# Scores of two attentions as two-part fp32r products on two halves of the array

## The chip, the core and the metric

The kernel runs on one core of one Trainium2 chip. The metric is the device time of one execution, in microseconds (us), as the median over runs. A core has TensorE (PE, with its weight loads shown as PEld), VectorE (DVE), ScalarE (ACT), GpSimd (POOL) and SyncE (SP), which here issues nearly all transfers. The engines run their own instruction lists and meet at semaphores.

## The reference

A small language model tower on 2 x 1024 tokens of width 256: a token embedding, then two layers, each with an attention and a feed-forward part, both added to the residual after a layer norm. Cut to what the change touches:

```python
# layer 0: 16 heads of 16
scores = einsum('bhqd,bhkd->bhqk', q, k) * hs ** (-0.5)
p = softplus(scores); p = p * p * causal
attn = p / (sum(p, axis=-1, keepdims=True) + 1e-09)
out = einsum('bhqk,bhkd->bhqd', attn, v)
# layer 1: 16 heads of 16
score = einsum('bhnd,bhmd->bhnm', q, k) * scale
score = where(causal, score, -inf)
attn = softmax(score, axis=-1)
out = einsum('bhnm,bhmd->bhnd', attn, v)
```

Layer 0 ends in a mixture of 8 experts (two per token), layer 1 in a gelu MLP with binarised weights.

## The kernel before

The phases run one after another: embedding, and for each layer the QKV phase, the attention, the projection and the feed-forward part.

**Splitting q and k.** The scores need more precision than a bf16 product has. So `qkv_phase` splits q and k in three bf16 parts. For each of 16 units of a layer (batch entry, q or k, half of the features, half of the tokens) PE makes 128 x 512 values in one of two banks (L415), ScalarE writes the high part (L388), VectorE the rest, the middle and the low part (L368, L372, L374) into one of two buffers of `splits`, and SP stores the three parts in DRAM (`scratch`, L449). ScalarE may write a buffer again only when the store of two units before has landed (`qk_out`); PE may write a bank again when L368 has read it.

**Stacks.** `load_stack` (L479) reads, for a group of four heads, the parts back: 6 x 16 rows for q and 6 x 16 for k, so that one matmul over 96 rows sums the six products of parts that matter (`Q_PARTS`, `K_PARTS`). `stacks` holds three groups (`i`), q and k, four heads and 1024 tokens. There are 8 groups a layer (2 batch entries x 4).

**Scores.** The keys of a group are cut in strips of 128 against 512 queries (`STRIPS`, 12 of them, 8 on the diagonal with 512, 384, 256 or 128 columns), and the strips in 20 units (`UNITS`): two heads of a wide strip, or four heads of one with 256 or 128 columns. `pe_scores` (L512) makes the scores of a unit, each followed on the diagonal by a matmul of `identb` with a mask (L516), 128 rows and 128 columns, which adds -1e30 above the diagonal. `place` gives each head its bank and column.

**Layer 0, `softplus_attention`.** Per unit VectorE caps the scores (L674), ScalarE takes exp and ln (L661, L663), VectorE the maximum of score and result (L684), POOL the square (L699). PE multiplies by the values five units later (L536, four heads on four parts of 32 array columns) and transposes the sums (L551). Score banks are a ring of three pairs; PE waits for L684 of three units before.

**Layer 1, `softmax_attention`.** The row maxima of a group are made ahead of it: 48 matmuls of queries against up to 512 keys (L1271, `MAXES`), 32 of them with a mask (L1274), in a ring of three banks, each reduced by VectorE (L1337). All 48 of the first group come before anything else; those of the next group are dealt out among the first 14 of a group's 20 units. Then PE transposes the maxima (L1280), VectorE splits them in three bf16 parts (L1350 to L1357), and SP writes these as rows 96 to 98 of the q stack, against rows of ones in the k stack (L1378, a POOL memset at the start of the phase), so that the scores (99 rows) come with the maximum subtracted. ScalarE takes exp (L1320) of a unit out of one of two pairs of banks. The first scores of a group wait for the rows of maxima (`m_out`).

Of the kernel before, what the change touches and what calls it, by code (L numbers as in the profile page):

```python
# [14 lines left out]
P = 128  # L15
# [5 lines left out]
def lm_tower(nc, ids, W0, w1_tok, wqkv0, wproj0, bproj0, router_w, router_b, expert_w, expert_b,  # L21
# [5 lines left out]
    B = 2  # L27
# [11 lines left out]
    KR = 6 * HD  # L39
    Q_PARTS, K_PARTS = (0, 0, 0, 1, 1, 2), (0, 1, 2, 0, 1, 0)  # L40
# [12 lines left out]
    scratch = nc.dram_tensor("qk_parts", (2, 2, 3, B * D, T), BF16, kind="Internal").ap()  # L53
# [3 lines left out]
    with ExitStack() as ctx:  # L57
# [268 lines left out]
        def ln_tensor(pe, n, xn, banks=(0, 1, 2, 3)):  # L326
# [10 lines left out]
        qk_ps, qk_hi, qk_r, qk_mid, qk_lo, v_ps, v_done, res_bias = (  # L337
            sem(n) for n in ("qk_ps", "qk_hi", "qk_r", "qk_mid", "qk_lo", "v_ps", "v_done", "res_bias"))
# [4 lines left out]
        def qkv_phase(layer, v_all, stacks):  # L343
            with ExitStack() as scope:
                xn = sb(f"xn{layer}", [P, TB, D], scope=scope)
                xT = sb(f"xT{layer}", [P, B, KC, T], scope=scope)
                splits = sb(f"splits{layer}", [P, 2, 3, 512], BF16, scope=scope)
                rest = sb(f"rest{layer}", [P, 2, 512], scope=scope)
# [11 lines left out]
                def _(dve):  # L360
                    for b in range(B):
                        ln_vector(dve, n0 + b, b, xn, known=(layer == 1))
                    with dve.Fori(0, B) as b:
                        m = b + m0
                        for u in range(NF):

                            dve.wait_ge(qk_hi, 1 + NF * m + u + 1)
                            nc.vector.scalar_tensor_tensor(rest[:, u % 2, :], ps[:, 4 + u % 2, :], factor(u),  # L368
                                                           splits[:, u % 2, 0, :], ALU.mult,
                                                           ALU.subtract).then_inc(qk_r, 1)  # L370
                            dve.wait_ge(qk_r, 1 + NF * m + u + 1)
                            nc.vector.tensor_copy(splits[:, u % 2, 1, :], rest[:, u % 2, :]).then_inc(qk_mid, 1)  # L372
                            dve.wait_ge(qk_mid, 1 + NF * m + u + 1)
                            nc.vector.tensor_tensor(splits[:, u % 2, 2, :], rest[:, u % 2, :], splits[:, u % 2, 1, :],  # L374
                                                    ALU.subtract).then_inc(qk_lo, 1)
# [30 lines left out]
                def _(pe):  # L406
                    def qk(b):
                        m = m0 + b
                        pe.wait_ge(xT_done, 1 + 4 * (n0 + b + 1))
                        for u in range(NF):  # L410
                            qk, f, c = u // 4, u // 2 % 2, u % 2

                            pe.wait_ge(qk_r, 1 + max(NF * m + u - 1, 0))
# [28 lines left out]
                def _(sp):  # L442
                    for b in range(B):
                        m = m0 + b
                        for u in range(NF):
# [4 lines left out]
                                         splits[:, u % 2, :, :]).then_inc(qk_out[u % 2], 16)  # L450
# [3 lines left out]

                            load_stack(sp, layer, 0, 0, stacks)

                if layer == 0:
# [16 lines left out]
        def load_stack(sp, layer, it, i, stacks):  # L474

            for qk, parts in ((0, Q_PARTS), (1, K_PARTS)):
                for r, part in enumerate(parts):
                    src = scratch[layer, qk, part, bass.ds(it * CW, CW), :]
                    sp.dma_start(stacks[r * HD:(r + 1) * HD, i, qk, :, :],  # L479
# [1111 lines left out]
```

## Time and profile before

| | us |
|---|---|
| median of 3 runs | 1288.48 |
| lowest, highest | 1286.76, 1295.07 |
| profiled execution | 1293.02 |
| its span | 1291.3 |
| mean granted TensorE clock in it | 0.843 of full |

| engine | busy us | share |
|---|---|---|
| PE | 1026.4 | 79% |
| DVE | 849.6 | 66% |
| ACT | 643.1 | 50% |
| POOL | 429.9 | 33% |

The span is that of the profiled execution from its first to its last instruction; what lies around it makes up the rest of its time. Busy shares are means over phases with different limits, so they say little by themselves. Times in rows of the timeline are counted from the start of the span. A matmul's end in the profile is modelled, and matmuls overlap in the pipeline, so the distance from one start to the next is what tells the cost of one. A matmul with fp32 operands is recorded as more than one record where it takes more than one pass.

### The profile page before, as it was taken

The numbers are of one execution on the slowest core, as the hardware profiler recorded it, in microseconds if no ns is written. First come the engines' busy times: TensorE is split into PE (matmuls) and PEld (weight loads), VectorE is DVE, ScalarE is ACT, GpSimd is POOL, SyncE is SP. The second block draws the span as 40 slices with busy tenths as digits, with TensorE's granted clock in tenths as the row PEclk, the third lists the DMA queues.
The fourth block names the chain that finished last, engine by engine and source line by source line (L and its number), as shares of the span: only waits on it lengthen the run. The fifth ranks groups of instructions, "written<-read, shape, count | busy, mean of one in ns | idle before, by whom it ended". The sixth has DMA issues, their size and how long they took to land. (4 is left out here: it accounts for less than half of the span.)

```text
span 1291.3 us, 17706 instructions
## 1 busy us (share of the span) xinstructions
PE 1026.4 (79%) x5617; PEld 523.1 (41%) x5617; DVE 849.6 (66%) x1561; ACT 643.1 (50%) x866; POOL 429.9 (33%) x337
## 2 busy tenths in 40 slices
PE   4877777776777776859999908788888988888999
PEld 4734321221222221734555505433343343336798
DVE  5384799998999997663444475577776666607422
ACT  2523788887888886212222203205544555563642
POOL 5230577776777776104445300130000000002100
PEclk9978667676666766858999959959999999998999
DMA  7026730330230000242222143661233330000000
GB/s 259 27 74 146 123 50 1 50 50 12 39 49 0 0 1 1 84 181 61 67 69 66 46 142 113 146 84 21 31 50 52 51 49 3 2 1 1 5 29 33
DMA packets 46748, 73.13 MB, mean 57 GB/s; under 512 B 8208, under 2 KB 28944, under 8 KB 46416
## 3 DMA queue, kind: packets, MB, share of 16 engines
q1 hardware_dynamic: 41648, 57.71, 21.4%
q0 software_dynamic: 5024, 14.42, 3.7%
q8 instruction: 45, 0.74, 0.3%
q14 instruction: 31, 0.25, 0.1%
HBM read 49.99 MB, written 21.89 MB: 56 GB/s over the span
## 5 line engine op out<-in xcount | busy, mean ns | idle before, releaser
L512 PE MATMUL ps<-stacks 96*128 96x512 bf16 (+7 forms) x768 | 242.6, 390 | 104.5 <-DVE soft_probs L684 94.0
L699 POOL TENSOR_TENSOR soft_probs<-soft_probs 128x1024 f32<-128x1024 f32 (+2 forms) x160 | 274.5, 1722 | 94.0 <-DVE soft_probs L684 93.8
L1337 DVE TENSOR_REDUCE mx<-ps 128x1 f32<-128x512 f32 (+3 forms) x384 | 186.3, 550 | 68.9 <-PE ps L1274 54.8
L1320 ACT ACTIVATE probs<-ps 128x1024 f32<-128x1024 f32 (+2 forms) x160 | 147.4, 937 | 153.1 <-PE ps L516 89.4
L512 PEld LDWEIGHTS ps<-stacks 96*128 96x128 bf16 (+1 forms) x768 | 75.2, 108 | 286.6 <-DVE soft_probs L684 189.1
L684 DVE TENSOR_TENSOR soft_probs<-ps,soft 128x1024 f32<-128x1024 f32 (+2 forms) x160 | 178.0, 1112 | 18.3 <-ACT soft L663 16.9
L674 DVE TENSOR_SCALAR soft<-ps 128x1024 f32<-128x1024 f32 (+2 forms) x160 | 177.3, 1109 | 11.6 <-PE ps L516 7.5
L661 ACT ACTIVATE soft<-soft 128x1024 f32<-128x1024 f32 (+2 forms) x160 | 154.8, 967 | 53.4 <-DVE soft L674 50.7
L663 ACT ACTIVATE soft<-soft 128x1024 f32<-128x1024 f32 (+2 forms) x160 | 155.4, 972 | 5.1
L1271 PE MATMUL ps<-stacks 96*128 96x512 bf16 (+3 forms) x384 | 113.8, 356 | 20.0 <-DVE mx L1337 17.0
L536 PE MATMUL ps<-soft_probs,vg 128*32 128x512 f32 (+3 forms) x768 | 121.4, 717 | 10.2 <-POOL soft_probs L699 5.1
L516 PE MATMUL ps<-mask_kq,identb 128*128 128x128 bf16 x512 | 115.6, 251 | 0.0
L536 PE MATMUL ps<-probs,vg 128*32 128x512 f32 (+3 forms) x768 | 81.7, 501 | 2.6 <-issue 2.6
L1030 DVE TENSOR_SCALAR gc<-ps 128x512 f32<-128x512 f32 x39 | 27.0, 692 | 86.3 <-ACT sig L1087 86.3
L490 POOL COPY vg<-v_attn 128x512 f32<-128x512 f32 (+1 forms) x16 | 9.6, 609 | 217.2 <-PE ps L536 217.1
L1161 PE MATMUL ps<-ew,sx 128*128 x156 | 81.0, 643 | 0.0
L415 PE MATMUL ps<-xT,wqkv_sb 128*128 128x512 f32 x128 | 65.2, 662 | 17.1 <-DVE rest L368 15.7
L1087 ACT ACTIVATE sig<-ps 128x256 f32<-128x256 f32 x39 | 14.9, 383 | 118.3 <-PE ps L1161 118.3
L1271 PEld LDWEIGHTS ps<-stacks 96*128 96x128 bf16 x384 | 37.1, 100 | 72.7 <-DVE mx L1337 58.0
L926 POOL DMA_INDIRECT y_rows<-ffn_xn,sidx x39 | 38.4, 985 | 78.2 <-DVE ffn_xn L1045 78.2
L1274 PE MATMUL ps<-mask_qk,identb 128*128 128x128 bf16 x256 | 57.9, 233 | 0.0
L516 PEld LDWEIGHTS ps<-mask_kq,identb 128*128 128x128 bf16 x512 | 57.1, 112 | 0.5
(196 smaller groups left out, 1395.7 us busy)
## 6 DMA issues: line engine op xcount, KB each, us to landing
stacks<-qk_parts SPq DMA_DIRECT2D x192, 128.0 KB, 6.0
qk_parts<-splits SPq DMA_DIRECT2D x32, 384.0 KB, 2.5
ew<-in_expert_w SPq DMA_DIRECT2D x8, 768.0 KB, 8.5
ffn_xT<-y_rows SPq DMA_DIRECT2D x16, 256.0 KB, 4.9
raw_w<-in_w SPq DMA_DIRECT2D x2, 1024.0 KB, 7.2
x_rows<-ffn_xn SPq DMA_DIRECT2D x2, 1024.0 KB, 5.6
out<-h SPq DMA_DIRECT2D x16, 128.0 KB, 1.7
wqkv_sb<-in_wqkv SPq DMA_DIRECT2D x2, 768.0 KB, 13.3
```

The costliest lines, as they stand in the source:

```text
L512: last = nc.tensor.matmul(ps[:, first_bank + bank, col:col + cols], stack[0:rows_, 1, j, i * P:(i + 1) * P], stack[0:rows_, 0, j, q0:q0 + ...
L516: last = nc.tensor.matmul(ps[:, first_bank + bank, col:col + P], identb[:], mask_kq[:], start=False, stop=True)
L536: last = nc.tensor.matmul(ps[32 * j:32 * j + 32, bank, 512 - cols:512], vg[:, i, j, :], prob(u)[:, half, col:col + cols], start=(i == 0), ...
L661: nc.scalar.activation(x, x, ACT.Exp).then_inc(e_done, 1)
L663: nc.scalar.activation(x, x, ACT.Ln, bias=1.0).then_inc(ln_done, 1)
L674: nc.vector.tensor_scalar(filled(soft[:, ring(i, s)], s), sc(i, s), CAP, None, ALU.min).then_inc(cap_done, 1)
L684: nc.vector.tensor_tensor(pr, sc(i, v), x, ALU.max).then_inc(mx_done, 1)
L699: nc.gpsimd.tensor_tensor(pr, pr, pr, ALU.mult).then_inc(sq_done, 1)
L1161: last = nc.tensor.matmul(ps[:, s % 2, :], sx[:, s % 2, k, :], ew[:, bass.ds(e, 1), k * 512:(k + 1) * 512], start=False, stop=(k == KC - 1))
L1271: scores = nc.tensor.matmul(ps[:, bank, 0:keys], stacks[0:KR, i, 0, j, t * P:(t + 1) * P], stacks[0:KR, i, 1, j, k0:k0 + keys], start=True ...
L1320: nc.scalar.activation(filled(probs[:, s % NP], s), filled(ps[:, 2 * (s % 2):2 * (s % 2) + 2, :], s), ACT.Exp).then_inc(p_done, 1)
L1337: nc.vector.reduce_max(dst, ps[:, MAX_BANKS[w % 3], 0:keys], AX.X).then_inc(am_done, 1)
```

## The change

- q and k are split in two parts of 32 bits (float32r, fp32 as TensorE reads it in one pass): ScalarE writes the high part, one VectorE operation the rest. The operations of L372 and L374 go. A store carries two parts of 4 bytes instead of three of 2 bytes.
- Three products of parts are summed instead of six: 48 rows (3 x 16) instead of 96, and 50 instead of 99 with the maxima, which also have two parts.
- Even heads of a group lie on partitions 0 to 63 of `stacks`, odd heads on 64 to 127, so `stacks` holds two heads side by side where it held four one behind the other. `load_stack` keeps 12 transfers of 128 KB (6 parts x 2 halves of the partitions).
- `pe_scores` issues the two heads of a pair one after the other, in different banks, and then their two masks. `MAXES` alternates between the halves too, but each of its matmuls is followed by its own mask.
- The memset of ones moves from the softmax attention to the QKV phase of layer 1, as two memsets of 32 partitions, and the first stack load there waits for them.
- The maxima go out in four transfers instead of three, after two VectorE operations instead of four.
- PE's wait in the QKV phase is for the one split operation instead of the first of three: the same operation of VectorE.

The diff, cut to its core:

```diff
-    KR = 6 * HD
-    Q_PARTS, K_PARTS = (0, 0, 0, 1, 1, 2), (0, 1, 2, 0, 1, 0)
+    KR = 3 * HD
+    Q_PARTS, K_PARTS = (0, 1, 0), (0, 0, 1)
...
-                            nc.vector.scalar_tensor_tensor(rest[:, u % 2, :], ps[:, 4 + u % 2, :], factor(u),
-                                                           splits[:, u % 2, 0, :], ALU.mult,
-                                                           ALU.subtract).then_inc(qk_r, 1)
-                            dve.wait_ge(qk_r, 1 + NF * m + u + 1)
-                            nc.vector.tensor_copy(splits[:, u % 2, 1, :], rest[:, u % 2, :]).then_inc(qk_mid, 1)
-                            dve.wait_ge(qk_mid, 1 + NF * m + u + 1)
-                            nc.vector.tensor_tensor(splits[:, u % 2, 2, :], rest[:, u % 2, :], splits[:, u % 2, 1, :],
-                                                    ALU.subtract).then_inc(qk_lo, 1)
+                            nc.vector.scalar_tensor_tensor(splits[:, u % 2, 1, :], ps[:, 4 + u % 2, :], factor(u),
+                                                           splits[:, u % 2, 0, :].bitcast(F32), ALU.mult,
+                                                           ALU.subtract).then_inc(qk_lo, 1)
...
                         if b == 0:
-
+                            if layer == 1:
+                                sp.wait_ge(ones_done, 1 + 2)
                             load_stack(sp, layer, 0, 0, stacks)
...
+                        for h2 in range(2):
+                            nc.gpsimd.memset(stacks[64 * h2 + 32:64 * h2 + 64, :, 1, :, :].bitcast(F32),
+                                             1.0).then_inc(ones_done, 1)
...
+                    src = scratch[layer, qk, part, bass.ds(it * CW, CW), :].rearrange("(j h d) t -> h d j t", h=2, d=HD)
+                    for h2 in range(2):
+                        sp.dma_start(stacks[64 * h2 + r * HD:64 * h2 + (r + 1) * HD, i, qk, :, :].bitcast(F32),
+                                     src[h2]).then_inc(stack_in[layer][i], 16)
...
-            for j in heads:
-                bank, col = place(u, j)
-                last = nc.tensor.matmul(ps[:, first_bank + bank, col:col + cols],
-                                        stack[0:rows_, 1, j, i * P:(i + 1) * P], stack[0:rows_, 0, j, q0:q0 + cols],
-                                        start=True, stop=not diag)
-                if diag:
+            for pair in (heads[n:n + 2] for n in range(0, len(heads), 2)):
+                for j in pair:
+                    bank, col = place(u, j)
+                    r0 = 64 * (j % 2)
+                    last = nc.tensor.matmul(ps[:, first_bank + bank, col:col + cols],
+                                            stack[r0:r0 + rows_, 1, j // 2, i * P:(i + 1) * P],
+                                            stack[r0:r0 + rows_, 0, j // 2, q0:q0 + cols], start=True, stop=not diag)
+                for j in pair if diag else ():
+                    bank, col = place(u, j)
                     last = nc.tensor.matmul(ps[:, first_bank + bank, col:col + P], identb[:], mask_kq[:],
                                             start=False, stop=True)
...
+                            bank, r0 = MAX_BANKS[w % 3], 64 * h2
                             diag = k0 + keys == (t + 1) * P
...
+                            scores = nc.tensor.matmul(ps[:, bank, 0:keys],
+                                                      stacks[r0:r0 + KR, i, 0, jj, t * P:(t + 1) * P],
+                                                      stacks[r0:r0 + KR, i, 1, jj, k0:k0 + keys],
+                                                      start=True, stop=not diag)
                             if diag:
                                 scores = nc.tensor.matmul(ps[:, bank, keys - P:keys], identb[:], mask_qk[:],
                                                           start=False, stop=True)
...
-                            pe_scores(2 * (s % 2), s, stacks[:, i], KR + 3).then_inc(sb_ps, 1)
+                            pe_scores(2 * (s % 2), s, stacks[:, i], KR + 2).then_inc(sb_ps, 1)
...
-                stacks = sb(f"stacks{layer}", [P, 3, 2, 4, T], BF16, scope=scope)
+                stacks = sb(f"stacks{layer}", [P, 3, 2, 2, T], F32R, scope=scope)
```

## Rows read from the trace of the kernel before

**Rows 1.** The page's 40 slices of 32 us: granted TensorE clock, in tenths.

```profile
PEclk9978667676666766858999959959999999998999
```

**Rows 2.** Busy time of each engine in stretches: PE, PEld, DVE, ACT, POOL, clock, DMA.

```profile
192.00:224.00 32.00, 23.51 (x132) 7.06 (x132) 29.85 (x34) 27.02 (x30) 22.58 (x15) 0.71 0.00 1
...
832.00:864.00 32.00, 24.56 (x96) 9.71 (x94) 24.11 (x53) 2.89 (x6) 14.96 (x6) 0.61 0.79 112
...
928.00:960.00 32.00, 28.41 (x231) 12.26 (x231) 21.37 (x50) 16.99 (x20) 0.61 (x1) 1.00 0.36 51
```

**Rows 3.** Waits in 880:1110, softmax: who, for whom, us in total, times, longest.

```profile
ACT probs L1320 <- PE ps L512: 53.1, 43, 2.8
...
PEld ps L1271 <- DVE mx L1337: 37.0, 87, 1.3
```

**Rows 4.** Waits in 160:500, softplus.

```profile
PEld ps L512 <- DVE soft_probs L684: 172.7, 118, 2.2
```

**Rows 5.** Timeline of PE, softmax: transposes of the maxima (start, duration, instruction).

```profile
894.89 0.29 PE L1280 MATMUL ps<-ident,mx 128*32 128x128 f32 x1
...
932.40 0.28 PE L1280 MATMUL ps<-ident,mx 128*32 128x128 f32 x1
```

**Rows 6.** Timeline of PE, softmax, clock 1.00: scores, masks, values.

```profile
934.54 0.22 PE L516 MATMUL ps<-mask_kq,identb 128*128 128x128 bf16 x1
934.60 0.38 PE L512 MATMUL ps<-stacks 99*128 99x512 bf16 x1
934.82 0.22 PE L516 MATMUL ps<-mask_kq,identb 128*128 128x128 bf16 x1
934.97 1.07 PE L536 MATMUL ps<-probs,vg 128*32 128x512 f32 x8
935.97 0.39 PE L512 MATMUL ps<-stacks 99*128 99x512 bf16 x1
```

**Rows 7.** Timeline of PE in the expert stage, clock 1.00.

```profile
647.84 0.38 PE L1150 MATMUL ps<-ident,ffn_xn 128*128 128x128 f32 x2
648.16 0.28 PE L1179 MATMUL ps<-eb,ones 3*128 x1
648.37 1.13 PE L1182 MATMUL ps<-ew,sa 128*128 x4
649.43 0.39 PE L1158 MATMUL ps<-eb,ones 3*128 x1
649.74 1.99 PE L1161 MATMUL ps<-ew,sx 128*128 x4
651.57 0.38 PE L1171 MATMUL ps<-ident,a_sb 128*128 128x128 f32 x2
```

**Rows 8.** MLP's fp32r products, grouped by form: count, busy us, mean ns.

```profile
L792 PE MATMUL ps<-w2T,hT 128*128 128x256 f32 x384 | 46.5, 282 | 0.0
L792 PEld LDWEIGHTS ps<-w2T,hT 128*128 128x128 f32 x384 | 46.5, 188 | 0.3
```

**Rows 9.** Timeline of VectorE: reduces of the first 48 maxima.

```profile
836.30 22.94 DVE L1337 TENSOR_REDUCE mx<-ps 128x1 f32<-128x128 f32 x48 [5.05 <-PE ps L1274]
```

**Rows 10.** Timeline of PE, softplus, at half clock.

```profile
257.51 1.06 PE L512 MATMUL ps<-stacks 96*128 96x512 bf16 x2
258.50 0.64 PE L536 MATMUL ps<-soft_probs,vg 128*32 128x128 f32 x8
```

**Rows 11.** Timeline of ScalarE and of VectorE, QKV phase of layer 1.

```profile
786.11 0.60 ACT L388 ACTIVATE splits<-ps 128x512 bf16<-128x512 f32 x1 [3.16 <-DMA qk_parts<-splits]
...
791.23 0.60 ACT L388 ACTIVATE splits<-ps 128x512 bf16<-128x512 f32 x1 [2.75 <-DMA qk_parts<-splits]
...
786.74 0.69 DVE L368 SCALAR_TENSOR_TENSOR rest<-ps,splits 128x512 f32<-128x512 f32 x1 [1.47 <-ACT splits L388]
787.47 0.43 DVE L372 CAST splits<-rest 128x512 bf16<-128x512 f32 x1
787.93 0.69 DVE L374 TENSOR_TENSOR splits<-rest,splits 128x512 bf16<-128x512 f32 x1
```

## What I predicted, and how it is worked out

> **What bounds the kernel now.** I read the page's slices first, for the TensorE clock: nearly all nines from slice 28 on (from 872 us), six to seven tenths in slices 5 to 16 (129 to 516 us) [rows 1]. Stages have different limits, so I then cut the span into stretches of 32 us [rows 2]. In the softplus attention (136 to 515 us) VectorE is busy 29.9 of 32 us at a granted clock of 0.71: VectorE is the bound. In the softmax attention (864 to 1158 us) PE is busy 28.4 of 32 us at clock 1.00, VectorE 21.4 and ScalarE 17.0: PE is the bound. The waits confirm both: in the softmax stage ScalarE waits 53 us for score matmuls (and about as long for the masks behind them), and PE's weight loads wait 37 us for the reduce_max results that free the three maxima banks [rows 3]; in the softplus stage PE's loads wait 173 us for VectorE [rows 4]. One softmax group takes 37.5 us, read from the transpose of the maxima, of which there is one per group [rows 5].
>
> **What a matmul and a switch cost.** At clock 1.00 a score of 512 columns starts 0.22 us before its mask, and a mask of 128 columns 0.06 us before the next score [rows 6]. A score with 96 or 99 rows and a mask with 128 rows follow each other without a gap. It is different where an instruction uses another part of the array. The mask ahead of the values, which use 32 array columns per head, takes 0.15 us instead of 0.06: 0.09 us lost. Its values are four heads on four column parts at once, four passes of 512 columns, 0.86 us of streaming, and the next score starts after 1.00: 0.14 more. The best model for row parts are the bias matmuls of the expert stage, with 3 rows [rows 7]. Two records of 128 fp32 columns (two passes of 0.055 us each, so 0.11 a record) take 0.22; from L1150 to L1179 it is 0.32: 0.10 lost. L1179 streams 256 columns (0.11) and takes 0.21: 0.10 lost. L1158 streams 512 (0.22) and takes 0.31: 0.09 lost. So each switch between the 3-row form and the full array costs 0.10 us. L1161 is four records of 0.43, 1.72, and takes 1.83: another 0.11 lost, because after a switch the 32-bit weights are not loaded ahead. L1182 shows both (0.86 of work in 1.06). In the MLP, fp32r weights of 128 columns and matmuls of 256 columns take 46.5 us for 384 of each, 0.12 a pair, so such a load needs about 0.11 us even in a good stream [rows 8].
>
> The new scores have 48 or 50 rows on rows 0 to 63 or 64 to 127, the masks keep all 128 rows. I take 0.10 for each switch between them. The bounds are 0 (the 96-row scores beside 128-row masks) and 0.15 (the mask ahead of the values); the 3-row rows are nearest, as they too are a row part of the array between full-array matmuls. The Trainium skill, TensorEngine Tiling (Array Packing), Key Properties, says that changing the tiling mode drains TensorE, while changing the tile inside one mode does not. It speaks against this change: by that rule each of the switches counted below costs its drain, without it none does; the bias matmuls of this trace agree with the rule.
>
> **The change in one softmax group, PE.** A group has 12 strips, 18432 score columns in 48 matmuls, 48 maxima matmuls of also 18432 columns, and 64 masks.
> - Scores: 24 pairs, two heads at once: half of 18432 columns at 0.22 per 512: -4.0 us. Maxima: only the 16 matmuls without a mask can pair up (8 pairs x 0.22): -1.8 us. The other 32 each have their own mask between them.
> - Switches: written out in order, the list of a group goes from half to full array 48 times (16 score pairs with masks, 32 maxima) and back 40 times (the other 8 times the values come next, which paid for a switch before too). 88 x 0.10 = +8.8 us.
> - Weights not loaded ahead: 40 x 0.11 = +4.4; 11 entries from the values x 0.07 (0.10 + 0.11 instead of the 0.14 of now) = +0.8.
> - The second head of a pair starts one load later: 32 pairs x 0.11 = +3.5.
> - Sum: +11.7 us on 37.5. The Trainium skill, TensorE: Matmul & The Clock Gate, Part 3, lets row tiles start 4 ns apart; an estimate by that page has 3.4 us less in each group and a total some 24 us lower. No row here shows row tiles side by side.
>
> PE idles 4.2 us of such a group now (3.6 of 32, [rows 2]). If more work on PE swallows all of it, the group grows by 7.5; if none, by 11.7. Which wait goes is undecided, so I take the middle, +9.6. Seven groups carry the maxima of the next: +67 us. The last has none: -4.0, 29 switches +2.9, loads 13 x 0.11 + 10 x 0.07 + 24 x 0.11 = +4.8, together +3.7; ScalarE covers part of it: +2 (0 to 4).
>
> **The 48 maxima ahead of the first group.** They take 22.9 us now, bound by VectorE's reduces [rows 9], at granted clock 0.61 in that stretch [rows 2]. At half clock 512 columns take 0.43, and two scores followed by values take 0.99, so a switch costs 0.13 [rows 10]. PE then needs 18432 columns less 8 x 512 (12.0) + 32 masks (3.5) + 64 switches (8.3) + 32 + 8 loads (4.4) = 28 us; at full clock about 19. Between the two: +3, and 0 to +6 as bounds. The maxima's own parts go from four VectorE operations to two (-0.5) and from three DMAs to four, on a queue with nothing behind them that is urgent: 0. The wait in front of the next group's first scores counts 64 instead of 48, and the DMAs go out five units earlier, so only the first group sees it.
>
> **QKV phases.** VectorE's three operations per unit become one. Two units share a cycle: the store of u must land before ScalarE writes the buffer for u+2. The cycle is 5.12 us (786.11 to 791.23), of which the two operations removed take 1.19 (787.43 to 788.62) and the store 2.61 [rows 11]. The store grows from 384 to 512 KB; if its time were all bytes it would grow by 0.87, if none, by 0. So 0.3 to 1.2 is saved per cycle; I take 0.75. PE's floor (eight records of 0.43, 3.4 us) isn't reached. Six such cycles per layer, two layers: -9 us (-3 to -14). The POOL memset of ones moves into the QKV phase of layer 1, where POOL does nothing else; the first stack load waits for it, and comes only after eight units of 2.6 us, some 20 us. Were the memset longer than that, it would hold the stores of the second batch, which queue behind the load on SP. Stack loads keep number (12) and bytes: 0.
>
> **Softplus attention.** The same pairs and switches add some 4 us of PE per group of 46, beside VectorE, which is the bound; PE idles for VectorE far longer than that [rows 4]. ScalarE and POOL work as before. 0 us; bounds -3 (the few us in which VectorE waits for scores) and +10, if PE at half clock comes late in the 128- and 256-column units.
>
> **Sum.** The profiled execution took 1293.0 us (span 1291.3 and 1.7 around it): 1293.0 + 67 + 2 + 3 - 9 + 0 = 1356. It lies 4.5 us above the median of the runs, 1288.5, so I predict 1352, slower by 5%. Its own range is 1325 to 1390 (switches 0.07 to 0.13).
>
> **Rivals.**
> - *No switch cost* (faster). If 64-row halves and the full array may follow each other as 96 rows and 128 do in [rows 6], a pair costs its two loads (0.22) and the masks load ahead: scores 24 x 0.22 = 5.3 instead of 7.9 and maxima -1.8: -4.4 us a group. 7 x -4.4 - 2.6 - 9 = -42: 1246. It decides below 0.06 us a switch, loads included (42 us over 7 x 88 + 29 + 64 = 709 switches). For it: no gap beside the 96-row scores. Against it: every 3-row matmul loses 0.10 on both sides.
> - *The clock falls too.* Clock 1.00 holds in the softmax stage, where PE has few gaps; in the softplus stage, where PE waits between units, it is 0.71, and in the stretch of the first maxima, where PE waits for VectorE, 0.61 [rows 2]. The new stage has a gap at each switch. Columns then take twice as long: 21.9 us of columns in a group (scores 3.9, maxima 6.0, masks 3.4, values 7.7, transposes 0.9) become 43.8 and 88 switches add 2.6: 71.5 instead of 47. At 0.71, six tenths of the time at half clock, a group takes 1 / (0.4/47 + 0.6/71.5) = 59: +12 x 7 = +84: 1436. Against it: PE will wait for no other engine there.
> - *The halves don't run at once.* Then the -4.0 and -1.8 go, and so does the +3.5: +2.3 x 8: 1370, inside the forecast's range; without switch costs it is about no change (1280 to 1295).
>
> **How the numbers follow.** Forecast, its range and the serial halves: 0.42. Clock falls, 1390 to 1500: 0.25. No switch cost: 0.18. Something between (switches at half their price, 1276 to 1325): 0.15, two thirds of it slower by over 1%. About 1% is what a measurement of this kernel can tell from no change. Faster 0.18, same 0.08, slower 0.74. The range 1260 to 1450 leaves out about 0.1 on each side: the better part of the no-cost case and the deeper falls of the clock.
>
> **What would show it.** In the softmax stage: start-to-start of score to mask 0.32 and mask to score 0.27 or more at full clock, where now 0.22 and 0.06; a group of about 47 us; PE's waits for VectorE gone and ScalarE's for PE longer; clock 1.00. In the QKV phases a cycle of 4.4 us. In the softplus stage a group of 46 us as now. It is wrong if masks follow scores without a gap, or if the two heads' scores start further apart than 0.11 us, or if the granted clock in the softmax stage is well below 1.

## The result, and the profile of the changed kernel

| | before | after |
|---|---|---|
| median of the runs, us | 1287.62 (1285.44 to 1295.07, 4 runs) | 1467.57 (1461.07 to 1474.34, 4 runs) |
| ratio, 95% interval | 1 | 1.139 (1.133 to 1.145) |
| profiled execution: time and span, us | 1293.0, 1291.3 | 1474.3, 1472.6 |
| granted clock over the span | 0.843 | 0.704 |

The change costs 14%, where 5% was forecast, and the time lies above the predicted range. Medians here and below hold all runs of a kernel; ratios leave out a run that is over 1.5% above the fastest of its kernel. The page's slices of the changed kernel (36.8 us each) answer to [rows 1]. From slice 25 to 37, the softmax attention, nearly all nines have become fives, sixes and sevens.

```profile
PE   5787787887788785999917889999999999999799
...
PEclk9897555555555585999967955756556566577899
```

The same stretches as in [rows 2], and 200 us from the first half of the softmax stage (columns: PE, PEld, DVE, ACT, POOL, clock, DMA):

```profile
192.00:224.00 32.00, 25.42 (x127) 8.03 (x126) 30.48 (x34) 27.06 (x29) 23.54 (x15) 0.55 0.08 14
832.00:864.00 32.00, 30.29 (x98) 16.99 (x96) 18.23 (x35) 6.03 (x12) 4.64 (x5) 0.76 0.81 146
928.00:960.00 32.00, 30.64 (x160) 13.20 (x160) 14.08 (x30) 13.20 (x15) 0.00 (x0) 0.77 0.35 51
...
900.00:1100.00 200.00, 194.00 (x862) 80.59 (x859) 92.06 (x188) 64.66 (x72) 1.84 (x3) 0.61 0.17 25
```

TensorE is busy 194 of 200 us, yet the granted clock is 0.61. As the clock has two levels, 1.2 and 2.4 GHz, that is 22% of the time at full clock and 78% at half. The kernel before has this in the same window, clock 0.98:

```profile
900.00:1100.00 200.00, 177.02 (x1389) 77.20 (x1388) 136.78 (x308) 101.81 (x115) 3.06 (x5) 0.98 0.29 41
```

One group of softmax, from one transpose of the maxima to the next, took 37.4 us (one of the seven took 42.2); it now takes 59.5 to 61.5, after a first of 58.7. The first interval of each kernel holds less work than the rest, as no group before it is being finished. From the first such transpose to ScalarE's table load ahead of the MLP it was 320.6 us and is 488.9: +168 of the 181 us that the span grew by. The rest: maxima ahead of the first group +7.0 (23.4 to 30.4), QKV phase of layer 0 -4.6 (71.9 to 67.3), of layer 1 +8.7 (65.0 to 73.6; both phases from one table load of ScalarE to the next), softplus attention +3.2 (381.0 to 384.2).

The waits of 925:1290 (who, for whom, us, times, longest). ScalarE and VectorE wait for TensorE; TensorE's waits for VectorE, 37 us in [rows 3], have shrunk to 12 although this window is longer:

```profile
ACT probs L1326 <- PE ps L514: 117.7, 45, 3.9
DVE mx L1343 <- PE ps L1280: 108.1, 102, 7.0
ACT probs L1326 <- PE ps L519: 98.1, 58, 3.7
...
PEld ps L1275 <- DVE mx L1343: 12.0, 24, 0.6
```

The timeline of PE, in a stretch at half clock and one at full clock:

```profile
1120.79 0.80 PE L514 MATMUL ps<-stacks 50*128 50x512 f32 x2
1121.52 0.40 PE L519 MATMUL ps<-mask_kq,identb 128*128 128x128 bf16 x2
1121.84 0.69 PE L539 MATMUL ps<-probs,vg 128*32 128x256 f32 x8
...
1130.78 0.38 PE L1275 MATMUL ps<-stacks 48*128 48x256 f32 x1
1131.09 0.23 PE L1280 MATMUL ps<-mask_qk,identb 128*128 128x128 bf16 x1
1131.25 0.85 PE L539 MATMUL ps<-probs,vg 128*32 128x384 f32 x8
...
1134.20 0.38 PE L514 MATMUL ps<-stacks 50*128 50x256 f32 x2
1134.52 0.28 PE L519 MATMUL ps<-mask_kq,identb 128*128 128x128 bf16 x2
1134.73 0.39 PE L514 MATMUL ps<-stacks 50*128 50x256 f32 x2
```

At full clock one product of 256 columns starts 0.31 us before its mask, two heads' products 0.32 before theirs: the second head is all but free. Of the 0.31, 0.11 is columns (half of [rows 6]'s 0.22 for 512), so 0.20 is a switch and a load of 32-bit weights. At half clock a pair of 512 columns takes 0.73. The maxima ahead of the first group, at half clock:

```profile
850.90 0.58 PE L1275 MATMUL ps<-stacks 48*128 48x256 f32 x1
851.41 0.29 PE L1280 MATMUL ps<-mask_qk,identb 128*128 128x128 bf16 x1
```

The product starts 0.51 us before its mask. 0.21 is columns, so a switch and a load cost 0.30 at half clock.

The projections. ScalarE's timeline in layer 1 (to set against [rows 11]) has two units in 4.15 us (794.37 to 798.52) instead of 5.12. VectorE's layer norm ahead of them, and POOL's memset of the ones:

```profile
794.37 0.60 ACT L382 ACTIVATE splits<-ps 128x512 fp32r<-128x512 f32 x1 [1.56 <-DMA qk_parts<-splits]
...
798.52 0.60 ACT L382 ACTIVATE splits<-ps 128x512 fp32r<-128x512 f32 x1 [1.55 <-DMA qk_parts<-splits]
```

```profile
770.32 10.52 POOL L456 MEMSET stacks<- 32x6144 f32 x2 [25.29 <-POOLq L799]
```

```profile
772.19 10.73 DVE L303 TENSOR_SCALAR xn<-h,mv,rsd 128x256 f32<-128x256 f32 x8
```

The eight operations of the norm took 2.67 us before (from 772.76). Now they take 10.73, 8 us more, and they end 2 us behind the memset. Half of the eight take 0.40 us at most, the longest takes 5.38, about as long as one of the two memsets (5.2 each).

### The profile page after: what moved, and what is told of

It reads as the page before. It is cut to its first block and busy times, and to the rows that moved or that the text cites. A ratio compares the mean times of both kernels' runs of the same rounds, so it can differ in the third digit from the quotient of the medians.

```text
span 1472.6 us, 17626 instructions
## 1 busy us (share of the span) xinstructions
PE 1256.4 (85%) x5617; PEld 619.7 (42%) x5617; DVE 832.4 (57%) x1481; ACT 645.4 (44%) x866; POOL 429.9 (29%) x338
## 5 line engine op out<-in xcount | busy, mean ns | idle before, releaser
L1343 DVE TENSOR_REDUCE mx<-ps 128x1 f32<-128x512 f32 (+3 forms) x384 | 200.9, 554 | 199.6 <-PE ps L1280 138.0
L514 PE MATMUL ps<-stacks 48*128 48x512 f32 (+7 forms) x768 | 241.1, 619 | 73.1 <-DVE soft_probs L687 65.5
L514 PEld LDWEIGHTS ps<-stacks 48*128 48x128 f32 (+1 forms) x768 | 101.3, 258 | 284.8 <-DVE soft_probs L687 143.6
L1275 PE MATMUL ps<-stacks 48*128 48x512 f32 (+3 forms) x384 | 179.6, 585 | 7.6 <-DVE mx L1343 5.3
L539 PE MATMUL ps<-soft_probs,vg 128*32 128x512 f32 (+3 forms) x768 | 141.2, 826 | 7.9 <-POOL soft_probs L702 4.0
L539 PE MATMUL ps<-probs,vg 128*32 128x512 f32 (+3 forms) x768 | 121.9, 724 | 0.6 <-issue 0.6
L1275 PEld LDWEIGHTS ps<-stacks 48*128 48x128 f32 x384 | 85.1, 264 | 46.4 <-DVE mx L1343 19.4
L519 PE MATMUL ps<-mask_kq,identb 128*128 128x128 bf16 x512 | 92.2, 277 | 0.0
L367 DVE SCALAR_TENSOR_TENSOR splits<-ps,splits 128x512 fp32r<-128x512 f32 x32 | 22.1, 691 | 74.2 <-ACT splits L382 74.2
L1433 POOL TENSOR_TENSOR h<-h,b_sb 128x256 f32 x16 | 14.3, 925 | 162.0 <-DVE mlp_xn L303 162.0
```

The costliest lines, as they stand in the source:

```text
L514: last = nc.tensor.matmul(ps[:, first_bank + bank, col:col + cols], stack[r0:r0 + rows_, 1, j // 2, i * P:(i + 1) * P], stack[r0:r0 + rows ...
L519: last = nc.tensor.matmul(ps[:, first_bank + bank, col:col + P], identb[:], mask_kq[:], start=False, stop=True)
L539: last = nc.tensor.matmul(ps[32 * j:32 * j + 32, bank, 512 - cols:512], vg[:, i, j, :], prob(u)[:, half, col:col + cols], start=(i == 0), ...
L1275: scores = nc.tensor.matmul(ps[:, bank, 0:keys], stacks[r0:r0 + KR, i, 0, jj, t * P:(t + 1) * P], stacks[r0:r0 + KR, i, 1, jj, k0:k0 + key ...
L1343: nc.vector.reduce_max(dst, ps[:, MAX_BANKS[w % 3], 0:keys], AX.X).then_inc(am_done, 1)
```

## The experiments

In the diffs `-` is the kernel named and `+` the experiment. Ratios are to the kernel before, with 95% intervals. "Clock" without more is that of 900:1100, in the softmax stage. That window holds three to six groups and not the whole stage; the clock from the first transpose of the maxima to the last is given at the end.

**1. Masks in the halves.** On the changed kernel: each mask as two matmuls of 64 rows in the half of its score; the ones are set later, as in experiment 4.

```
-  matmul(ps[..., col:col + P], identb[:], mask_kq[:], start=False, stop=True)
+  for x in range(2):
+      matmul(ps[..., col:col + P], ident_h[r0:r0 + 64, x, :], mask_kq_h[r0:r0 + 64, x, :], ...)
```

> The changed kernel, but each mask is added by two matmuls of 64 rows in the half of the array in which its scores were made (identity and mask are held twice, by halves), so no score is followed by a full-array matmul; the memset of ones also waits for the layer norm, as in e4. Theory A (switches between halves and full array cost 0.2 to 0.3 us each at full clock with the weights behind them, and with the gaps the clock falls): from the start of a score to its mask the loss goes, a softmax group takes 30 to 38 us instead of 61, the clock there is over 0.9, the total 1240 to 1300 us. Theory B (the fp32r products or the half-array form are slow by themselves, whatever stands between them): a group stays over 50 us, total over 1400. Theory C (only the clock, from fewer columns, and not the switches): fewer columns stream than before and none of them longer, so the clock stays near 0.7 and the group near 45 us, total some 1350.

1342.14 us, ratio 1.043 (1.039 to 1.048), groups of 40.8 to 49.8 us, clock 0.86. Without the switches beside the masks 125 us of the loss are gone, a part of them by the later ones. But groups of 30 to 38 us don't come: the time and the group are near Theory C's (some 1350, 45), which had put the loss down to the clock and not to the switches. PE's timeline at full clock:

```profile
1127.90 0.50 PE L1286 MATMUL ps<-stacks 48*128 48x512 f32 x1
1128.24 0.28 PE L1292 MATMUL ps<-mask_qk_h,ident_h 64*128 64x128 bf16 x2
1128.46 1.07 PE L550 MATMUL ps<-probs,vg 128*32 128x512 f32 x8
```

The product takes 0.34: 0.22 of columns, no switch, and still 0.12 of load.

**2. The full array.** On the changed kernel: the products read all 128 partitions, thus both heads at once. The scores are sums over two heads, and the exponent's scale and the denominator are changed to keep numbers finite; the output isn't the reference's. Larger memsets make both QKV phases longer, so only the attention stages are compared.

```
-  matmul(ps[...], stack[r0:r0 + rows_, 1, ...], stack[r0:r0 + rows_, 0, ...], ...)
+  matmul(ps[...], stack[:, 1, ...], stack[:, 0, ...], ...)
```

> The changed kernel with each score product over all 128 partitions instead of its half: full array throughout, no switches but those of the values, fp32r as in the changed kernel. It sums two heads, so the outputs are not the reference's (the exp is scaled and the sum shifted to keep numbers finite), and larger memsets at the start of both QKV phases make these longer: only the attention stages are to be read. Theory A: a softmax group is back at 37 to 40 us at clock 1.00, as scores one behind the other and masks cost what they did before. Theory B (32-bit weights and products are what is slow): a group of over 50 us. The step from score to mask at 512 columns is 0.22 us by A, 0.4 by B.

1319.15 us in one run, groups of 38.7 to 44.3, most of them 41.2; clock 0.99. In PE's timeline:

```profile
1000.10 0.48 PE L514 MATMUL ps<-stacks 128*128 128x256 f32 x2
1000.42 0.28 PE L519 MATMUL ps<-mask_kq,identb 128*128 128x128 bf16 x2
1000.51 0.42 PE L1275 MATMUL ps<-stacks 128*128 128x384 f32 x1
1000.78 0.23 PE L1280 MATMUL ps<-mask_qk,identb 128*128 128x128 bf16 x1
1000.81 0.36 PE L1275 MATMUL ps<-stacks 128*128 128x256 f32 x1
```

384 columns and their load take 0.27 where the columns are 0.17: 0.10 for weights of 32 bits, with no switch near. Then the mask takes 0.03 to 0.04, where [rows 6] have 0.06. Two products of 256 columns, one after the other, take 0.32 to their masks, with 0.21 of columns: one load shows and not two, so the second load runs behind the first product. What shows is the load behind a mask. A group has 48 products or pairs with masks; at 0.08 to 0.10 each they cost some 4 to 5 us (an estimate from these rows), and the group is 3.8 us longer than the 37.4 of the kernel before. And the clock stays up.

**3. Fill.** On the changed kernel: ahead of each mask a matmul of zeros over the full array, with the columns of its score. It adds work and mends nothing, unless the clock rises.

```
+  matmul(ps[:, first_bank + bank, col:col + cols], zeros[:, 0:P], zeros[:, 0:cols], start=False, stop=False)
```

> The changed kernel with work added: ahead of each mask a full-array matmul of zeros over as many columns as its score has (10240 columns a group in the scores and as many in the maxima, 8.5 us at full clock, 17 at half). Adds no switch. If the clock is what makes a group 61 us (Theory A: a group at full clock would take some 41), more columns between the gaps keep the clock up and a group takes about 50 us at a clock over 0.9: total 1380 to 1420, faster than the changed kernel with more work. If the clock does not answer to it (rival: the clock is only a consequence of waiting), the group takes 70 to 78 us and the total is over 1530.

1479.31 us, ratio 1.142 (1.134 to 1.151): no gain, neither the 1380 to 1420 of Theory A nor the rival's 1530. Yet the clock rose from 0.61 to 0.79, and the time is that of the changed kernel although its groups hold over 8 us more streaming at full clock. The clock rose with the added work; the work costs what the clock gives back.

**4. Late ones.** On the changed kernel: the memset waits for the second layer norm.

```
+  pool.wait_ge(xn_done, 1 + TB * (n0 + 2))
```

> The changed kernel; the POOL memset of ones in the QKV phase of layer 1 waits until VectorE has written the second layer norm. Theory: the memset shut VectorE's layer norm out for 8 us (8 operations took 10.7 us instead of 2.7), so the phase gets 8 us shorter and the total 1459. Rival: the layer norm was late for another reason or the memset now holds up the splits instead: total as before, 1467.

1468.09 us, ratio 1.140 (1.137 to 1.143). The QKV phase of layer 1 is 63.8 us instead of 73.6, and the norm is back:

```profile
767.12 2.67 DVE L303 TENSOR_SCALAR xn<-h,mv,rsd 128x256 f32<-128x256 f32 x8
```

So the memset was what held VectorE's norm. The total doesn't show it: the softmax stage took 6.5 us more in this profile (clock 0.59), and the runs of the changed kernel are 13 us apart anyway.

**5. Halves in bf16.** On the changed kernel: the two parts, the stacks and the maxima in bf16 (less exact), all else kept. The stores and the loads of the stacks move half the bytes.

```
-  stacks = sb(f"stacks{layer}", [P, 3, 2, 2, T], F32R, scope=scope)
+  stacks = sb(f"stacks{layer}", [P, 3, 2, 2, T], BF16, scope=scope)
```

> The changed kernel with its two parts in bf16 instead of fp32r (stack, stores, maxima; the low bits of q and k are left out, so the outputs are less exact). Halves of the array, switches, pairs and the number of columns stay. It takes out what 32-bit weights cost. From e2, a 256-column fp32r score in the full array takes 0.09 us more to its mask than its columns; in the changed kernel 0.20 more. Theory A (two costs, 0.1 for each switch and 0.1 for 32-bit weights that nothing hides): score to mask at 256 columns and full clock 0.22 us instead of 0.31, mask to next score 0.12 to 0.16 as before; the group 48 to 56 us instead of 61, the clock still under 0.85. Rival (the switch itself is nothing and the 32-bit weights are all of it): score to mask 0.12, the group back at 33 to 37 us and clock 1.00.

1337.67 us, ratio 1.038 (1.036 to 1.040), groups of 43.1 to 52.4, clock 0.77. At full clock:

```profile
1000.96 0.28 PE L514 MATMUL ps<-stacks 50*128 50x256 bf16 x2
1001.18 0.28 PE L519 MATMUL ps<-mask_kq,identb 128*128 128x128 bf16 x2
1001.39 0.28 PE L514 MATMUL ps<-stacks 50*128 50x256 bf16 x2
```

The pair takes 0.22 to its masks: 0.11 of columns and 0.11 of switch. Against 0.32 with 32 bits, the weights are the other 0.10. Pairs, 48 rows and switches remain, and the clock is still low.

**6. The switches alone.** On the kernel before: each mask as two matmuls on rows 0 to 63; its products keep 96 or 99 rows, bf16, one head at a time.

```
-  matmul(ps[:, first_bank + bank, col:col + P], identb[:], mask_kq[:], ...)
+  for x in range(2):
+      matmul(ps[:, first_bank + bank, col:col + P], ident_h[0:64, x, :], mask_kq_h[0:64, x, :], ...)
```

> The kernel before, with bf16 parts, 96 rows and all its columns; only the masks change: each is two matmuls of 64 rows on rows 0 to 63 of the array instead of one of 128 rows, so every mask puts a switch before and behind it (64 a group in the softmax stage) and streams 128 columns more. Correct outputs. Theory A: two switches of 0.1, a second mask of 0.06 and its weights of up to 0.1, 0.32 to 0.36 us per mask, +20 to +23 us a group, PE 57 to 60 us a group at full clock, and the clock under 0.9: total over 1440. Rival (the halves as such are free and only 32-bit weights or paired heads cost): +0.06 per mask, +4 us a group at most, total 1290 to 1325, clock as before.

1471.79 us, ratio 1.138 (1.131 to 1.144): a loss as large as that of the change, with none of its gains or its other costs. The trace is of an execution of 1484.62 us; its groups take 48.7 to 71.2 us, clock 0.64 in 900:1100 and 0.76 from the first transpose to the last (first row). The last two groups ran at full clock (second row):

```profile
895.31:1309.52 414.21, 399.69 (x2227) 130.67 (x2228) 192.24 (x410) 134.55 (x149) 3.06 (x5) 0.76 0.14 20
1240.00:1290.00 50.00, 48.61 (x341) 18.42 (x339) 26.74 (x59) 20.46 (x23) 0.61 (x1) 1.00 0.01 1
```

There a group is 48.9 us, 11.5 over 37.4, or 0.18 for each of its 64 masks: switch in, switch out, and the second matmul, less what idle time they fill. Theory A had 57 to 60 at full clock, so it had the work too high, and its total was met because the clock fell further. All seven groups together take 414 us; at 48.9 each they would take 342, so some 72 us are clock and some 80 are work. The edit adds switches and also matmuls in half of the array, and no run parts these two.

**7 and 8. No masks,** in the changed kernel and in the kernel before; nothing else differs. Both leave the causal masks out.

```
-  stop=not diag)
-  for j in pair if diag else ():
+  stop=True)
+  for j in ():
```

> The changed kernel without its causal masks (the outputs are those of an attention over more keys). No full-array matmul is left between the scores, so the halves follow each other without switches, and columns are 17920 instead of 22016 in a group with two heads at once. Theory A: a softmax group of 33 to 37 us, some 25 us less than the 61.4 now, of which masks themselves are 3.6 at full clock; the clock over 0.8. Rival (the halves or the fp32r products are slow by themselves): over 50 us.

> The kernel before without its causal masks, to stand beside e7. PE loses 64 masks of 0.056 us in a group: 37.4 less 3.6 of which part was hidden, 34 to 36 us a group at clock 1.00. If e7 is shorter than this, the score products of the change are faster by themselves and the masks between them spend it.

The changed kernel without masks has no switch beside its products but those of the values and of the transposes. It takes 1362.04 us (one run), groups of 50.5 after a first of 40.6 (one, at clock 0.61, of 46.4), clock 0.53. TensorE is busy 187.4 of 200 us:

```profile
900.00:1100.00 200.00, 187.42 (x819) 78.84 (x815) 103.87 (x230) 78.84 (x89) 2.46 (x4) 0.53 0.23 33
```

The kernel before without masks takes 1271.4, groups of 35.8, clock 1.00:

```profile
900.00:1100.00 200.00, 169.95 (x1119) 59.05 (x1118) 146.15 (x333) 106.77 (x121) 3.06 (x5) 1.00 0.28 39
```

This was the miss that taught most. I had held the switches for the cause of the low clock, and expected 33 to 37 us at over 0.8. With the new products it is low without any mask.

**9. Products twice.** On experiment 7: each product issued twice in place.

```
-  last = nc.tensor.matmul(...)
+  for _ in range(2):
+      last = nc.tensor.matmul(...)
```

> The changed kernel with the causal masks left out (so its numbers aren't the reference's), and every product for scores and for maxima issued twice in a row into the same place, which gives the same result as once. The same kernel with each product once had softmax groups of 50.5 us at a granted clock of 0.53, though its TensorE has neither switches nor waits. The products carry 144 matmuls a group more now. Theory A (the granted clock is what makes the groups long, and it falls because two products of 48 rows run at once and leave TensorE with too few columns streamed): the added work brings the clock up, to over 0.8, and the groups get shorter although they hold more: 42 to 47 us. Theory B (the groups are long for their own work and the low clock is beside the point, or the clock stays low whatever is added): the clock stays at 0.5 to 0.6 and the groups grow by the added columns at half clock, to 65 to 75 us.

1349.94 us (one run), groups of 41.8 to 50.0, clock 0.88. Each group holds 96 matmuls more (48 products for scores and 48 for maxima; the 144 expected was a miscount), and the seven groups take 317 us instead of 339. What was slow in experiment 7 was the clock.

```profile
900.00:1100.00 200.00, 182.37 (x1281) 100.25 (x1279) 110.98 (x248) 84.81 (x95) 2.46 (x4) 0.88 0.22 33
```

**12. One half.** On experiment 7: all products read rows 0 to 49, the second head's too (masks left out, second head wrong). As many products of the same size, but never two at once.

```
-  r0 = 64 * (j % 2)
+  r0 = 0
```

> The changed kernel without causal masks, with every product for scores and maxima reading rows 0 to 49 of the stacks, those of the second head too (so its numbers aren't the reference's: masks are left out and the second head's products are the first one's). Nothing else changes: as many products, of 48 or 50 rows and 32 bits, each of the same columns, but two in a row now stand in the same half of the array and can't run at once. With the two halves in use the groups of softmax took 50.5 us at a granted clock of 0.53. Theory A (the clock falls because the two products run at once, so that TensorE streams the same columns in less time): the clock is 0.85 or more in the softmax stage and a group takes 38 to 45 us, shorter although no product has company any more. Theory B (it is products of 48 rows, or of 32 bits, in a tile of half the array that pull the clock down, one at a time too): the clock stays at 0.5 to 0.65 and the groups grow to 60 us and more, as each pair now takes twice its time.

1444.45 us (one run), groups of 58.3 after a first of 46.0, clock 0.50 throughout:

```profile
900.00:1100.00 200.00, 195.52 (x694) 100.59 (x691) 85.68 (x188) 68.52 (x77) 1.84 (x3) 0.50 0.20 31
```

Theory B, though not quite its 60 us: running at once isn't what lowers the clock. What it does is save 7.8 us a group at half clock (50.5 against 58.3). Set this beside experiment 2: as many 32-bit products of as many columns, one at a time, over 128 rows instead of 48 or 50, and the clock is 0.99.

**10. Maxima in pairs.** On the changed kernel: the products of both heads' maxima, then both masks.

```
-  product(w), mask(w), product(w + 1), mask(w + 1)
+  product(w), product(w + 1), mask(w), mask(w + 1)
```

> The changed kernel with the maxima products of the two heads issued next to each other, and the two masks behind both, instead of product, mask, product, mask: on the diagonal tiles 16 switches of tile less in each group of a softmax stage, and the products of the maxima run at once as those of the scores do. Same result. Theory A (switch at 0.11 us, weights of 32 bits not hidden at 0.1 us, and the clock): 16 x 0.11 + 16 x 0.1 is about 3.5 us less work a group at full clock and 5 at half, groups of 55 to 58 us, 1430 to 1445 us in all; the clock stays at about 0.6, so this mends little. Theory B (the clock follows the work, less of it lets it fall further): groups stay at 60 to 62 us and the time at 1461 to 1474 us.

1455.27 us, ratio 1.129 (1.125 to 1.134), 12 us under the changed kernel; groups of 55.3 to 63.8, clock 0.58:

```profile
900.00:1100.00 200.00, 173.76 (x867) 65.99 (x867) 90.37 (x190) 64.49 (x71) 1.84 (x3) 0.58 0.17 25
```

TensorE's work went down, but it now stands idle 26 of 200 us instead of 6, as the loads wait for maxima banks (0.5 to 0.8 us at a time). The clock says little here: experiment 4, with the softmax stage of the changed kernel, has 0.59. A small gain, less than Theory A had.

**11. Four buffers.** On the kernel before: a ring of four for the split queries and keys.

```
-  splits = sb(f"splits{layer}", [P, 2, 3, 512], BF16, scope=scope)
+  splits = sb(f"splits{layer}", [P, 4, 3, 512], BF16, scope=scope)
-  act.wait_ge(qk_out[u % 2], 1 + 16 * (NF // 2 * m + u // 2))
+  act.wait_ge(qk_out[u % 4], 1 + 16 * (NF // 4 * m + u // 4))
```

> The kernel before with four buffers instead of two for the split queries and keys between VectorE and the store, nothing else. It asks where the time that the change saves in the projections comes from. In the kernel before two units take 5.12 us, with 3.7 us of VectorE's work for them and 3.4 us of TensorE's; the changed kernel, with one split operation less, takes 4.15 us. Theory A (each unit waits for the store of its buffer to land): with four buffers the two units come down to 3.7 to 4.2 us, each of the two projection stages gets 4 to 8 us shorter, and the time is 1274 to 1281 us, faster than both kernels with no change to the products. Theory B (the queue moves the stores no faster, or the load of the stacks that follows sets the end): the stages stay within 2 us of 71.9 and 65.0 us, and the time within 1284 to 1290 us.

1267.58 us, ratio 0.983 (0.981 to 0.986): 1.7% faster than the kernel before, and by more than expected. ScalarE's timeline no longer names the store:

```profile
773.17 0.60 ACT L388 ACTIVATE splits<-ps 128x512 bf16<-128x512 f32 x1 [1.19 <-PE ps L415]
774.96 0.60 ACT L388 ACTIVATE splits<-ps 128x512 bf16<-128x512 f32 x1 [1.19 <-PE ps L415]
776.75 0.60 ACT L388 ACTIVATE splits<-ps 128x512 bf16<-128x512 f32 x1 [1.19 <-PE ps L415]
```

Two units take 3.58 us, VectorE's three operations on each; the two phases take 59.7 and 54.1 us instead of 71.9 and 65.0, and the softmax groups stay at 37.4. It gives more than the change's shorter split did, without touching a product.

## Why the prediction was wrong

The step that failed is that the softmax stage keeps its clock: "a group of about 47 us" at "clock 1.00", on which the sum of 1352 and "Its own range is 1325 to 1390" rest. The clock was 0.61 and a group took 61 us. The reason given for it, "PE will wait for no other engine there", came true and did not help: TensorE was busy 194 of 200 us and had half clock 78% of the time. Point by point:

- **A switch, 0.10 us:** right. 0.11 with bf16 (experiment 5); 0.20 with the load, of which 0.10 is the load.
- **Weights of 32 bits not loaded ahead, 0.11 us:** right in size at full clock, 0.10 (experiments 2 and 5), where a mask stands ahead of the product. [rows 8] don't show this cost: a pair there takes 0.12 us with 0.11 of columns, so its load is nearly all hidden. At half clock a switch and a load took 0.30, where 0.24 was computed.
- **The second head one load later, 3.5 us a group:** wrong, it is nearly nothing (0.32 for a pair, 0.31 for one). The Trainium skill, TensorEngine Tiling (Array Packing), Key Properties, says that different tiles can load and compute in parallel; the trace agrees (0.32 against 0.31). The estimate by the Trainium skill, TensorE: Matmul & The Clock Gate, Part 3, was the better one for this term.
- **The work of a group, 47 us at full clock and 71.5 at half:** about right. Of 61.4 us, 22% at full clock is 13.5 and the rest 47.9; 13.5/47 + 47.9/71.5 is 0.96 of a group. The sum was 4% high, in the direction of the second head's term.
- **The clock in the softmax stage:** the failed step. At 1.00 a group of that work is some 45 us; at 0.61 it is 61. The rival "the clock falls too" gave 59 us and 1436, and 1390 to 1500 as its range; its clock of 0.71, borrowed from the softplus stage, was too high. It is what happened, and it had a chance of 0.25. Its reason, gaps at the switches, is at most part of the cause: in experiment 6, where only the masks are changed, the clock falls (0.76 over the stage), but in experiments 7 and 12 it falls further with products of 48 and 50 rows and no masks (0.53, 0.50), and in experiment 2 the same count of products over 128 rows keeps it (0.99).
- **First maxima, +3 (0 to 6):** +7, a little outside: 30.4 us, more than the 28 computed at half clock, as a switch and a load cost 0.30 there and not 0.24 (some 2 us over 32 maxima).
- **The projections:** the cycle of two units fell by 0.97 us, where 0.75 was taken from 0.3 to 1.2: right. Layer 0 gained half of the -9 as forecast (-4.6), layer 1 lost 8.7. The memset of the ones was put at nothing as "POOL does nothing else", which looks at the wrong engine: VectorE's norm ran beside it and lost 8 us. Experiment 4 shows it: without it the phase of layer 1 is 63.8 us, 1.2 under before. The Trainium skill, SBUF — State Buffer, Who interferes with whom, has a VectorE tensor_scalar in one of its two-port modes block fully while a GpSimd instruction holds the ports that they share; the trace agrees, 10.73 us instead of 2.67, with one operation as long as a whole memset.
- **Softplus attention, 0 (-3 to +10):** right, +3.2. The clock fell there too, 0.71 to 0.55 in 192:224, and VectorE's bound hid it.

**What stays open.** That the low clock makes the groups long is shown: the sum above accounts for the group with it, and with more work the clock rose and the groups got shorter (experiments 7 and 9). What pulls the clock down is shown in part only. Over the seven groups, from the first transpose of the maxima to the last, the clocks are:

| kernel | clock | matmuls of the stage in half of the array |
|---|---|---|
| no masks, kernel before | 0.98 | never |
| full array | 0.98 | never |
| kernel before | 0.97 | never |
| products twice | 0.86 | products |
| fill | 0.82 | products, 32 bits; full-array matmuls added |
| masks in the halves | 0.79 | products and masks |
| switches alone | 0.76 | masks |
| halves in bf16 | 0.73 | products, bf16 |
| the change | 0.60 | products, 32 bits |
| late ones; maxima in pairs | 0.59 | the same |
| no masks, changed kernel | 0.52 | the same |
| one half | 0.50 | the same, one at a time |

Every kernel with matmuls in half of the array is below every kernel without. TensorE's busy share doesn't sort them (187 of 200 us at 0.53, 170 of 200 at 1.00). Empty rows, switches and loads that show come together in most of these kernels, and no run isolates one. Experiments 2 and 12 differ in the rows and in the masks, so the rows are the likeliest cause of their difference and not shown to be the only one. Experiments 2, 7, 8, 9 and 12 are one run each, but their clocks differ by far more than the 0.60 and 0.59 of one and the same softmax stage in the change and in experiment 4. A version of the change with masks outside TensorE wasn't tried.

## What to carry to other kernels

Half the passes on half the rows isn't half the time. Before products move into a part of the array, count the switches between part and full (0.10 us each here) and the loads of 32-bit weights behind a short matmul (0.10 each), and then ask what the clock will be in a stage where fewer rows work: a stage with a clock of 1.00 under a TensorE bound has its whole column time once more to lose (21.9 us of a group here, against 8.8 forecast for the switches). Where an operation is moved to an idle engine, look at what the engine beside it does at that time; and where a wait names a store, another pair of buffers can be a cheaper cure than less work (21 us here).

## What the runs showed that I had not expected

- Half clock with a TensorE that hardly waits: 0.50 over 200 us at 195.5 us busy (experiment 12). The Trainium skill, TensorE: Matmul & The Clock Gate, Part 1, puts the clock down to how busy TensorE has been of late; the busy time of the profile isn't the measure of it here.
- More work in less time: 96 more matmuls in a group, and seven groups 22 us shorter (experiments 7 and 9).
- Masks split in two matmuls of 64 rows, the only edit, cost 14% (experiment 6).
- A memset of 32 partitions on POOL held a run of eight short VectorE operations for 8 us, while in the kernel before one of 10.33 us held none of the reductions of [rows 9] beside it:

```profile
835.80 10.33 POOL L1378 MEMSET stacks<- 3x12288 bf16 x1 [90.60 <-POOLq L344]
```
